# A two-layer conditioned FFN with a mixture of experts: routing by halves, and expert weights split earlier

## The chip, the cores and the metric

One core of one Trainium2 chip. The metric is the device time of one execution in microseconds; the number for a kernel is the median of its runs.

## The reference, cut to what matters

1024 tokens (32 x 32) of width 256, fp32. Layer 0 gathers a 32 x 32 matrix per batch entry, mixes, and runs attention, a gated FFN of width 1024 and a low-rank modulation. Layer 1 has a linear condition with an adapter, and a mixture of experts; `h` below is the condition's output:

```
H = einsum('btd,od->bto', x, W);  h = H + scaled low-rank adapter of x
probs = softmax(h @ router_w.T)                      # 16 experts
top_vals, top_idx = top_k(probs, 4)
top_vals = top_vals / maximum(top_vals.sum(-1), 1e-9)
comb = zeros((N, 16)).at[arange(N)[:, None], top_idx].add(top_vals)
y = einsum('eni,eih->enh', silu(h @ w_gate) * (h @ w_up), w_down)   # width 176
routed = einsum('enh,ne->nh', y, comb)
shared = silu(h @ sh_gate) * (h @ sh_up) @ sh_down                  # width 704
out = x + routed + sigmoid(h @ sh_gate_w) * shared
```

## The kernel before, in words

The order of the work is written out by hand: one instruction list for each of five engines (SyncE, called SP, issues loads; GpSimd is POOL, ScalarE is ACT, VectorE is DVE, TensorE is PE), tied by semaphores.

Products are made nearly fp32-exact by splitting each operand into a rounded high part (`_h`, an ACT copy into fp32r) and a low part (`_l`, value minus high part, mostly a DVE or POOL subtraction), and by three matmuls, high x high, high x low, low x high (`product`, L1318 to L1323). So each weight has to be split before its use. This holds for the experts' gate/up weights `e_gu` (16 experts of 2 x 352 columns per partition) and for their down weights: `dnA`, rows 0 to 127 of the 176, and `dnB`, the 48 rows left, packed twice into 96 partitions.

Stages, in time order. Layer 0's attention ends near 99 us. Its gate/up and down products run to 151; in each step ACT applies Silu and rounds, DVE multiplies and subtracts. Then layer 1's condition (152 to 166): transposes of x1, `x1T_h` on ACT (L776) and `x1T_l` on DVE, products with `w1` and the adapter, then `rows` (ACT, L782), its transposes and `hT_h`, `hT_l` (L787, L1107).

Routing: PE multiplies by the router (`lgT`), ACT copies, PE turns the logits into bank 4. DVE copies them (`lg_sb`, L1112), takes the maximum and subtracts it; ACT takes the exponential (L792); DVE sums, inverts, multiplies, finds the eight largest of each tile of 128 tokens (MAX8, L1122) and their indices (L1125), `hot`, `member` (L1128 to L1131). PE counts (`ranks`, L1566), behind both halves of the first shared product. DVE's `find_slots` (L1132) turns ranks into slot numbers after `s_mul(1)`. POOL then scatters 8 tiles x 4 choices = 32 times 128 token rows to `slots_d` in DRAM (L586), so that each tile of 128 slots belongs to one expert.

Shared expert: six chunks (`shared_gu`, L1579, and `shared_down`, L1596, two chunks behind). For chunk half i ACT does `s_silu`, `s_high`, DVE `s_mul`, `s_low`. The experts' `e_gu` are split in between: `split_high` and `split_low` say which experts in which step i, ACT `expert_high` (L826), DVE `expert_low` (L1201). POOL makes `sgu_l` for chunks 0 to 2 and `sdn_l`. Behind the shared expert DVE adds it to the residual (L1227), ACT rounds and DVE subtracts `dnB` in four groups (L880, L1276), then `dnA` in four groups (L886, L1269); DVE's wait there for 30 of the scatters (`scattered[0]`).

Tile loop (from 234): for 47 slot tiles SP loads `slot_rows` from `slots_d` (after all scatters), PE turns them (L1629), ACT and DVE split them (`e_in_h` L848, `e_in_l` L1234), PE does gate/up with the tile's expert, and so on; `y` is added to `sum_d` in DRAM by POOL's indirect DMA (L597) for 44 of them. PE has eight warm matmuls (L1674) ahead of the loop. At the end the sums are loaded back, added and stored.

POOL's queue in this part: `rw_l`, `rows`' token column (L575), `sgu_l` of chunk 2 (L578), the waits for `filled`, `dest_ready`, `slot_ready`, the 32 scatters, the 44 sends. SP's: loads of `aT`, `w1`, `bm` and `e_gu` (from 101), `dnB` for experts 8 to 15 after `down_mm` 4 (L473), the shared weights, then the rest of `dnB` and `dnA` behind `sgu_mm` 10 and 12.

```
            pool.wait_ge(dest_ready, 1)
            pool.wait_ge(slot_ready, 1)
            for i in range(TILES):
                for k in range(TOPK):
                    pool.indirect_dma_start(slots_d, ...
```

## Time and profile before

| what | us |
|---|---|
| median of 3 runs (lowest, highest) | 358.89 (358.72, 361.26) |
| the profiled execution's own time | 360.06 |
| its span in the profile | 358.3 |
| PE / DVE / ACT / POOL busy | 308.2 / 246.4 / 201.2 / 148.0 |

The span runs from the first to the last instruction of the profile; 1.76 of the profiled execution's own time lie outside it. Times of rows are microseconds from the span's start. A bracket at the end of a timeline row gives the idle time of that engine before the row and what ended it. Durations of instructions that follow each other on one engine overlap a little, since they are pipelined. A high share of busy time says nothing of which engine ends a stage; for that the chain is read.

### The profile page before, as it was taken

The numbers are of one execution on the slowest core, as the hardware profiler recorded it, in microseconds if no ns is written. First come the engines' busy times: TensorE is split into PE (matmuls) and PEld (weight loads), VectorE is DVE, ScalarE is ACT, GpSimd is POOL, SyncE is SP. The second block draws the span as 40 slices with busy tenths as digits, with TensorE's granted clock in tenths as the row PEclk, the third lists the DMA queues.
The fourth block names the chain that finished last, engine by engine and source line by source line (L and its number), as shares of the span: only waits on it lengthen the run. The fifth ranks groups of instructions, "written<-read, shape, count | busy, mean of one in ns | idle before, by whom it ended". The sixth has DMA issues, their size and how long they took to land.

```text
span 358.3 us, 6477 instructions
## 1 busy us (share of the span) xinstructions
PE 308.2 (86%) x2017; PEld 256.7 (72%) x2017; DVE 246.4 (69%) x664; ACT 201.2 (56%) x431; POOL 148.0 (41%) x117
## 2 busy tenths in 40 slices
PE   0699989988979999988989999269999999999860
PEld 0368755545637998978768889049989999999760
DVE  2498668889556447662599789946657667666846
ACT  1366779597655444234647594716666666666500
POOL 6700015136300044100027777704767677677700
PEclk9999999999999999999999999759999999999996
DMA  4389999000459400060014448524787788788794
GB/s 142 100 284 290 294 295 341 4 0 0 119 157 395 153 0 3 0 148 0 2 48 143 134 146 267 184 76 83 126 134 119 129 129 127 120 139 124 123 288 146
DMA packets 46844, 49.36 MB, mean 138 GB/s; under 512 B 5004, under 2 KB 45132, under 8 KB 46812
## 3 DMA queue, kind: packets, MB, share of 16 engines
q1 hardware_dynamic: 38684, 38.71, 35.0%
q0 software_dynamic: 8128, 10.25, 18.8%
q8 instruction: 18, 0.29, 0.3%
q14 instruction: 14, 0.11, 0.1%
HBM read 27.86 MB, written 21.07 MB: 137 GB/s over the span
## 4 chain that ended last, share of the span: by engine, by line
PE 37%; DVE 17%; DMA 16%; issue 11%; POOL 9%; ACT 9%; SPq 0%; POOLq 0%; DVEq 0%; ACTq 0%
PE bank L1322 29%; POOL slots_d L586 8%; DMA sum_d<-y,dest 7%; DMA slot_rows<-slots_d 4%; DMA sums_in<-sum_d 2%; PE bank L1629 2%; DVE kx L991 2%; DVE g_sb L1083 2%; ACT exd L674 2%; ACT up L662 1%; DMA consts<-in_consts 1%; POOL sum_d L597 1%; DMA slots_d<-rows,slot 1%; DMA wgath<-in_cond_w,cond_rows 1%; PE bank L1436 1%
## 5 line engine op out<-in xcount | busy, mean ns | idle before, releaser
L597 POOL DMA_INDIRECT sum_d<-y,dest x44 | 69.2, 1573 | 37.3 <-ACT y L860 16.9
L586 POOL DMA_INDIRECT slots_d<-rows,slot x32 | 36.1, 1128 | 11.6 <-issue 9.4
L1322 PE MATMUL bank<-e_gu_h,e_in_h 128*128 x94 | 35.2, 374 | 0.7 <-DVE e_in_l L1234 0.7
L538 POOL TENSOR_TENSOR ex<-ex,rtotal 128x512 f32<-128x512 f32 x8 | 8.4, 1051 | 55.8 <-DVE rtotal L1012 55.8
L1322 PE MATMUL bank<-e_gu_h,e_in_l 128*128 x94 | 31.0, 330 | 0.0
L1322 PE MATMUL bank<-e_gu_l,e_in_h 128*128 x94 | 31.0, 330 | 0.0
L852 ACT ACTIVATE sil<-bank 128x176 f32<-128x176 f32 x47 | 14.9, 318 | 27.5 <-PE bank L1322 27.5
L1234 DVE TENSOR_TENSOR e_in_l<-bank,e_in_h 128x256 fp32r<-128x256 f32 x47 | 19.9, 424 | 14.3 <-ACT e_in_h L848 14.2
L1240 DVE TENSOR_TENSOR act<-sil,bank 128x128 f32<-128x128 f32 x47 | 13.5, 288 | 21.6 <-ACT sil L852 21.5
L860 ACT ACTIVATE y<-bank,wd 128x256 f32<-128x256 f32 x44 | 20.9, 475 | 7.7 <-PE bank L1666 7.7
L1629 PE MATMUL bank<-consts,slot_rows 128*128 128x128 f32 x94 | 19.2, 289 | 4.2 <-DMA slot_rows<-slots_d 4.0
L1077 DVE TENSOR_TENSOR act_l<-g_sb,act_h 128x512 fp32r<-128x512 f32 x16 | 11.1, 693 | 16.4 <-ACT act_h L762 8.4
L762 ACT ACTIVATE act_h<-g_sb 128x512 fp32r<-128x512 f32 x16 | 10.1, 632 | 21.5 <-DVE g_sb L1083 21.5
L848 ACT ACTIVATE e_in_h<-bank 128x256 fp32r<-128x256 f32 x47 | 17.8, 379 | 6.5 <-PE bank L1629 6.2
L1247 DVE TENSOR_TENSOR actT_l<-bank,actT_h 128x256 fp32r<-128x256 f32 x47 | 19.6, 416 | 0.0
L1322 PEld LDWEIGHTS bank<-e_gu_h,e_in_h 128*128 128x128 f32 x94 | 18.2, 194 | 1.2 <-issue 1.1
L1322 PE MATMUL bank<-wd_h,act_h 128*128 128x256 f32 x64 | 18.3, 285 | 0.5 <-ACT g_sb L768 0.5
L1322 PEld LDWEIGHTS bank<-e_gu_l,e_in_h 128*128 128x128 f32 x94 | 18.4, 195 | 0.0
L1322 PE MATMUL bank<-hT_h,sgu_h 128*128 128x512 f32 x44 | 17.5, 398 | 0.9 <-DVE s_g L1161 0.6
L1322 PEld LDWEIGHTS bank<-e_gu_h,e_in_l 128*128 128x128 f32 x94 | 18.2, 194 | 0.0
L1322 PE MATMUL bank<-wd_l,act_h 128*128 128x256 f32 x64 | 18.1, 283 | 0.0
L1322 PE MATMUL bank<-wd_h,act_l 128*128 128x256 f32 x64 | 18.1, 283 | 0.0
(283 smaller groups left out, 1045.7 us busy)
## 6 DMA issues: line engine op xcount, KB each, us to landing
slot_rows<-slots_d SPq DMA_DIRECT2D x47, 132.5 KB
e_gu<-in_e_gu SPq DMA_DIRECT2D x8, 704.0 KB, 9.7
slots_d<-fill SPq DMA_DIRECT2D x5, 1060.0 KB, 13.6
sum_d<-fill SPq DMA_DIRECT2D x3, 1152.0 KB, 13.2
dnA<-in_e_dn SPq DMA_DIRECT2D x2, 1024.0 KB, 8.2
sums_in<-sum_d SPq DMA_DIRECT2D x2, 1024.0 KB, 7.9
sgu<-in_s_gu SPq DMA_DIRECT2D x10, 128.0 KB, 2.3
res<-in_x SPq DMA_DIRECT2D x2, 512.0 KB, 5.2
```

What stands on the lines that cost most here:

```text
L586: pool.indirect_dma_start(slots_d, bass.IndirectOffsetOnAxis(slot[:, i * TOPK + k:i * TOPK + k + 1], 0), rows[:, i, :], None, bounds_check ...
L597: pool.indirect_dma_start(sum_d[s % SUMS], bass.IndirectOffsetOnAxis(dest[:, s:s + 1], 0), y[:, s % RING, :], None, bounds_check=TOK + P - ...
L762: A(act_h[:, i // 2, half(i % 2)], g_sb[:, i % 3, :], ACT.Copy).then_inc(act_hi, 1)
L848: A(e_in_h[:, s % 2], bank[2 + s % 2][:, 0:D].rearrange("p (k n) -> p k n", k=KC), ACT.Copy).then_inc(r_hi, 1)
L852: A(sil[:, s % 2], bank[s % 2][:, 0:IM], ACT.Silu).then_inc(r_sil, 1)
L860: A(y[:, r, :], bank[6 + s % 2][:, 0:D], ACT.Copy, scale=wd[:, s:s + 1]).then_inc(r_y, 1)
L1077: V.tensor_tensor(act_l[:, f % 2, half(i % 2)], g_sb[:, i % 3, :], act_h[:, f, half(i % 2)].bitcast(F32), ALU.subtract).then_inc(act_lo, 1)
L1234: V.tensor_tensor(e_in_l[:, q], bank[2 + q][:, 0:D].rearrange("p (k n) -> p k n", k=KC), e_in_h[:, q].bitcast(F32), ALU.subtract).then_inc ...
L1240: V.tensor_tensor(act[:, q, 0:P], sil[:, q, 0:P], bank[q][:, IM:IM + P], ALU.mult)
L1247: V.tensor_tensor(actT_l[:, q], bank[4 + q][:, 0:2 * P], actT_h[:, q].bitcast(F32), ALU.subtract).then_inc(r_actT, 1)
L1322: ins = MM(out, a_, b_, start=start and j == 0, stop=stop and j == len(parts) - 1, **kw)
L1629: ins = TR(bank[2 + s % 2][:, P * k:P * k + P], slot_rows[:, s % RING, P * k:P * k + P], I)
```

## The change

Constants: `FIRST` = 2, `OVER_GATE` = 5, `BY_GATE` = 5, `BY_POOL` = 4, `EARLY` = 8.

- Routing on logits, by halves of 4 tiles: PE turns the halves into banks 4 and 5; DVE copies, MAX8 and indices of logits. ACT takes exponentials per tile with the peak as bias and the sum as accumulator output: 16 logits and the top 4, 16 activations, two sign-changed copies of the peaks. Maximum, subtraction, sum, inverse and multiplication of probabilities on DVE go; the normalized weights come from the two sums.
- `ranks` stands on PE between the two halves of the first shared product. `find_slots` and the weights stand on DVE ahead of `s_mul(0)`, behind a wait for both halves of the exponentials. The tile count of an expert is a rounding by a large constant instead of a comparison and a sum. Slots come in two parts, tiles 0 and 1, then the rest; POOL waits for the second part ahead of tile 2.
- ACT rounds experts 5 to 9 behind layer 0's last `act_high`, then, behind `xam_h`, two groups of `dnB` and three experts; the eight others stay among the shared expert's steps. POOL subtracts the first four, DVE the fifth, two groups of `dnB` and three more during layer 1's condition.
- `dnB` for experts 8 to 15 is loaded after the last gate product instead of the last down product. `dnB_hi1` lies over `hot` and `prod` instead of `y`.
- POOL copies the chosen experts into `rows` and no longer makes `sgu_l` of chunk 2, which goes to DVE. POOL subtracts groups 2 and 3 of `dnA` behind its scatters; DVE keeps 0 and 1. The second half of `dnA` has a load semaphore of its own, and ACT waits for `sdn_mm` 4 ahead of all `dnA` roundings.

The diff, without the memory layout and the lists of semaphores; of `expert_high`, `dnB_high`, `expert_low`, `dnB_low`, which are moved, mostly the new place is shown:

```
@@ -33,6 +33,9 @@
+FIRST = 2
+OVER_GATE, BY_GATE, BY_POOL, EARLY = 5, 5, 4, 8
+WHOLE = float(1 << 23)
@@ -343,9 +347,11 @@
-        split_order = [(EXP // 2 + j) % EXP for j in range(EXP)]
-        split_high = {4: (0, 2), 5: (2, 5), 6: (5, 7), 7: (7, 8), 8: (8, 12), 9: (12, 14), 10: (14, 16)}
-        split_low = {4: (0, 2), 5: (2, 4), 6: (4, 6), 7: (6, 7), 8: (7, 9), 9: (9, 11), 10: (11, 13), 11: (13, 16)}
+        split_order = [(OVER_GATE + j) % EXP for j in range(EXP)]
+        split_high = {4: (8, 10), 5: (10, 11), 6: (11, 12), 7: (12, 13), 8: (13, 15), 9: (15, 16)}
+        split_low = {4: (8, 9), 5: (9, 10), 6: (10, 11), 7: (11, 12), 8: (12, 13), 9: (13, 15), 10: (15, 16)}
@@ -461,7 +467,8 @@
-                sp.dma_start(dnA[:, a:b], t["e_dn"][a:b, 0:P, :].rearrange("e p n -> p e n")).then_inc(ld_down, 16)
+                sp.dma_start(dnA[:, a:b], t["e_dn"][a:b, 0:P, :].rearrange("e p n -> p e n")).then_inc(
+                    ld_down if a == 0 else ld_l1, 16)
@@ -470,7 +477,7 @@
-            sp.wait_ge(down_mm, 4)
+            sp.wait_ge(gate_mm, 2 * FC)
@@ -571,21 +578,31 @@
+            for j in range(BY_POOL):
+                e = split_order[j]
+                pool.wait_ge(egu_hi, j + 1)
+                G.tensor_tensor(e_gu_l[:, e], e_gu[:, e], e_gu_h[:, e].bitcast(F32), ALU.subtract).then_inc(l1_lo, 1)
...
-            pool.wait_ge(sgu_hi, 3)
-            G.tensor_tensor(sgu_l[:, 0], sgu[:, 0], sgu_h[:, 0].bitcast(F32), ALU.subtract).then_inc(sh_lo_pool, 1)
+            pool.wait_ge(member_ready, 1)
+            G.tensor_copy(rows[:, :, D + TOPK:D + 2 * TOPK], top_f[:]).then_inc(dest_ready, 1)
...
-            pool.wait_ge(dest_ready, 1)
-            pool.wait_ge(slot_ready, 1)
+            pool.wait_ge(dest_ready, 2)
...
+                if i in (0, FIRST):
+                    pool.wait_ge(slot_ready, 1 if i == 0 else 2)
...
+            for g in (2, 3):
+                pool.wait_ge(egu_hi, EXP + g + 1)
+                G.tensor_tensor(dnA_l[:, 4 * g:4 * g + 4], dnA[:, 4 * g:4 * g + 4], dnA_h[:, 4 * g:4 * g + 4].bitcast(F32),
+                                ALU.subtract).then_inc(sh_lo_pool, 1)
@@ -770,6 +787,23 @@
+            def expert_high(j):
+                e = split_order[j]
+                A(e_gu_h[:, e], e_gu[:, e], ACT.Copy).then_inc(egu_hi, 1)
+            def dnB_high(i):
+                g = dnB_order[i]
+                act_e.wait_ge(ld_dnB[g // 2], 32 if g >= 2 else 128)
+                if i == 1:
+                    act_e.wait_ge(act_lo, 2 * FC)
+                if i >= 2:
+                    act_e.wait_ge(dnB_split, i - 1)
+                A(dnB_hi[i % 2][:], dnB[:, 4 * g:4 * g + 4], ACT.Copy).then_inc(dnB_round, 1)
+            act_e.wait_ge(ld_exp, 16 * 8)
+            for j in range(BY_GATE):
+                expert_high(j)
@@ -777,6 +811,11 @@
+            dnB_high(0)
+            dnB_high(1)
+            act_e.wait_ge(down_mm, 4)
+            for j in range(BY_GATE, EARLY):
+                expert_high(j)
@@ -788,8 +827,15 @@
-            act_e.wait_ge(lgx_ready, 1)
-            A(lgx[:], lgx[:], ACT.Exp).then_inc(lge_ready, 1)
+            for h in range(2):
+                act_e.wait_ge(top_found, h + 1)
+                A(lgm[:, 2, 4 * h:4 * h + 4], top_v[:, 4 * h:4 * h + 4, 0], ACT.Copy, scale=-1.0).then_inc(peak_ready, 1)
+                act_e.wait_ge(peak_ready, h + 1)
+                for i in range(4 * h, 4 * h + 4):
+                    A(lgx[:, i], lg_sb[:, i, 0:EXP], ACT.Exp, bias=lgm[:, 2, i:i + 1], accum_out=lgm[:, 1, i:i + 1])
+                    ins = A(top_e[:, i], top_v[:, i, 0:TOPK], ACT.Exp, bias=lgm[:, 2, i:i + 1],
+                            accum_out=lgm[:, 0, i:i + 1])
+                ins.then_inc(lge_ready, 1)
@@ -821,17 +867,14 @@
+            s_silu(0)
+            s_silu(1)
...
+                if i >= 2:
+                    s_silu(i)
@@ -870,19 +913,12 @@
+            dnB_high(2)
+            dnB_high(3)
+            act_e.wait_ge(sdn_mm, 4)
...
+                if g in (0, 2):
+                    act_e.wait_ge(*((ld_down, 32) if g == 0 else (ld_l1, 64)))
@@ -1101,6 +1137,23 @@
+            def expert_low(j):
+                e = split_order[j]
+                dve.wait_ge(egu_hi, j + 1)
+                V.tensor_tensor(e_gu_l[:, e], e_gu[:, e], e_gu_h[:, e].bitcast(F32), ALU.subtract).then_inc(egu_lo, 1)
+            def dnB_low(i):
+                g = dnB_order[i]
+                dve.wait_ge(dnB_round, i + 1)
+                V.scalar_tensor_tensor(dnB_r[:, 4 * g:4 * g + 4], dnB_hi[i % 2][:].bitcast(F32), K["low_row"][0:2 * IB],
+                                       dnB[:, 4 * g:4 * g + 4], ALU.mult, ALU.add).then_inc(dnB_split, 1)
+            expert_low(BY_POOL)
+            dnB_low(0)
+            dnB_low(1)
+            for j in range(BY_POOL + 1, EARLY):
+                expert_low(j)
@@ -1108,21 +1161,15 @@
-            dve.wait_ge(lg_mm, 1)
-            V.tensor_copy(lg_sb[:].rearrange("p t e -> p (t e)"), bank[4][:, 0:TILES * SEQ]).then_inc(lg_ready, 1)
-            dve.wait_ge(lg_ready, 1)
-            lg = lg_sb[:, :, 0:EXP]
-            link(V.reduce_max(lgm[:, 0, :], lg, AX.X))
-            V.tensor_tensor(lgx[:], lg, spread(lgm[:, 0, :], 2, EXP), ALU.subtract).then_inc(lgx_ready, 1)
-            dve.wait_ge(lge_ready, 1)
-            link(V.reduce_sum(lgm[:, 1, :], lgx[:], AX.X))
-            link(V.reciprocal(lgm[:, 2, :], lgm[:, 1, :]))
-            link(V.tensor_tensor(lgx[:], lgx[:], spread(lgm[:, 2, :], 2, EXP), ALU.mult))
-            for i in range(TILES):
-                ins = V.max(top_v[:, i], lgx[:, i])
-            link(ins)
-            for i in range(TILES):
-                ins = V.max_index(top_i[:, i], top_v[:, i], lgx[:, i])
+            for h in range(2):
+                dve.wait_ge(lg_mm, h + 1)
+                link(V.tensor_copy(lg_sb[:, 4 * h:4 * h + 4].rearrange("p t e -> p (t e)"), bank[4 + h][:, 0:4 * SEQ]))
+                for i in range(4 * h, 4 * h + 4):
+                    ins = V.max(top_v[:, i], lg_sb[:, i, 0:EXP])
+                ins.then_inc(top_found, 1)
+                dve.wait_ge(top_found, h + 1)
+                for i in range(4 * h, 4 * h + 4):
+                    ins = V.max_index(top_i[:, i], top_v[:, i], lg_sb[:, i, 0:EXP])
@@ -1134,15 +1181,17 @@
-                link(V.tensor_tensor(over[:], spread(count, 2, TILES), spread(K["tile_edge"], 1, EXP), ALU.is_gt))
-                link(V.reduce_sum(ntile[:], over[:], AX.X))
+                link(V.tensor_scalar(near[:], count, 1.0 / P, (P / 2 - 0.5) / P, ALU.mult, ALU.add))
+                link(V.tensor_scalar(ntile[:], near[:], WHOLE, -WHOLE, ALU.add, ALU.add))
...
-                link(V.tensor_tensor(prod[:], hot[:], spread(where[:], 2, TOPK), ALU.mult))
-                with nc.allow_low_precision(reason="a slot's number"):
-                    V.reduce_sum(slot[:], prod[:].rearrange("p t k e -> p (t k) e"), AX.X).then_inc(slot_ready, 1)
+                for a, b in ((0, FIRST), (FIRST, TILES)):
+                    link(V.tensor_tensor(prod[:, a:b], hot[:, a:b], spread(where[:, a:b], 2, TOPK), ALU.mult))
+                    with nc.allow_low_precision(reason="a slot's number"):
+                        V.reduce_sum(slot[:, TOPK * a:TOPK * b], prod[:, a:b].rearrange("p t k e -> p (t k) e"),
+                                     AX.X).then_inc(slot_ready, 1)
@@ -1182,24 +1231,19 @@
+            dve.wait_ge(lge_ready, 2)
+            link(V.scalar_tensor_tensor(lgm[:, 3, :], lgm[:, 1, :], 1e-9, lgm[:, 0, :], ALU.mult, ALU.max))
+            link(V.reciprocal(lgm[:, 3, :], lgm[:, 3, :]))
+            dve.wait_ge(h1_ready, 4)
+            V.tensor_tensor(rows[:, :, D:D + TOPK], top_e[:], spread(lgm[:, 3, :], 2, TOPK), ALU.mult)
+            find_slots()
...
-            link(V.reduce_sum(lgm[:, 0, :], top_v[:, :, 0:TOPK], AX.X))
-            link(V.tensor_scalar(lgm[:, 1, :], lgm[:, 0, :], 1e-9, None, ALU.max))
-            link(V.reciprocal(lgm[:, 2, :], lgm[:, 1, :]))
-            dve.wait_ge(h1_ready, 4)
-            V.tensor_tensor(rows[:, :, D:D + TOPK], top_v[:, :, 0:TOPK], spread(lgm[:, 2, :], 2, TOPK), ALU.mult)
-            V.tensor_copy(rows[:, :, D + TOPK:D + 2 * TOPK], top_f[:])
...
-            find_slots()
-            s_mul(2)
...
+            s_gu_low(2)
+            s_mul(2)
...
-            def expert_low(j):
-                e = split_order[j]
-                dve.wait_ge(egu_hi, j + 1)
-                V.tensor_tensor(e_gu_l[:, e], e_gu[:, e], e_gu_h[:, e].bitcast(F32), ALU.subtract).then_inc(egu_lo, 1)
@@ -1220,7 +1264,7 @@
-            dve.wait_ge(lge_ready, 2)
+            dve.wait_ge(lge_ready, 3)
@@ -1269,18 +1313,11 @@
+            dnB_low(2)
+            dnB_low(3)
...
+            dnA_low(0)
+            dnA_low(1)
@@ -1560,8 +1597,9 @@
-                ins = TR(bank[4][:, SEQ * i:SEQ * i + SEQ], lgT[:, P * i:P * i + P], I[0:SEQ, 0:SEQ])
-            ins.then_inc(lg_mm, 1)
+                ins = TR(bank[4 + i // 4][:, SEQ * (i % 4):SEQ * (i % 4) + SEQ], lgT[:, P * i:P * i + P], I[0:SEQ, 0:SEQ])
+                if i % 4 == 3:
+                    ins.then_inc(lg_mm, 1)
@@ -1578,10 +1616,10 @@
-                if f < 3:
-                    pe.wait_ge(sh_lo_pool, (1, 2, 4)[f])
+                if f < 2:
+                    pe.wait_ge(sh_lo_pool, f + 1)
...
-                    pe.wait_ge(sgu_lo_dve, f - 2)
+                    pe.wait_ge(sgu_lo_dve, f - 1)
@@ -1592,6 +1630,8 @@
+                    if i == 0:
+                        ranks()
@@ -1613,8 +1653,6 @@
-                if f == 0:
-                    ranks()
@@ -1674,7 +1712,8 @@
-            pe.wait_ge(egu_lo, EXP)
+            pe.wait_ge(egu_lo, EXP - BY_POOL)
+            pe.wait_ge(l1_lo, 4 + BY_POOL)
@@ -1689,7 +1728,8 @@
-                        pe.wait_ge(dnA_lo, 4)
+                        pe.wait_ge(dnA_lo, 2)
+                        pe.wait_ge(sh_lo_pool, 5)
```

## Rows read from the trace of the kernel before

**Rows 1.** The page's fourth part: the chain that ended last, by line.

```profile
PE bank L1322 29%; POOL slots_d L586 8%; DMA sum_d<-y,dest 7%; DMA slot_rows<-slots_d 4%; DMA sums_in<-sum_d 2%; PE bank L1629 2%; DVE kx L991 2%; DVE g_sb L1083 2%; ACT exd L674 2%; ACT up L662 1%; DMA consts<-in_consts 1%; POOL sum_d L597 1%; DMA slots_d<-rows,slot 1%; DMA wgath<-in_cond_w,cond_rows 1%; PE bank L1436 1%
```

**Rows 2.** The chain in order of time (start us, us, what).

```profile
183.52 1.81 DVE prod L1143
185.35 0.70 DVE slot L1145
...
230.51 3.55 DMA slots_d<-rows,slot
234.13 2.22 DMA slot_rows<-slots_d
...
238.23 2.12 PE bank L1322 x6
```

**Rows 3.** Timeline of POOL (start, us, engine, line, op): first scatter.

```profile
186.98 1.20 POOL L586 DMA_INDIRECT slots_d<-rows,slot  x1 [2.21 <-DVE slot L1145]
```

**Rows 4.** Timeline of PE at the shared expert's start and end.

```profile
173.31 0.50 PE L1322 MATMUL bank<-hT_h,sgu_h 128*128 128x512 f32 x1
...
179.80 0.23 PE L1570 MATMUL bank<-member,before_b 128*128 128x128 bf16 x1 [0.75 <-DVE member L1131]
...
180.48 0.47 PE L1322 MATMUL bank<-hT_h,sgu_h 128*128 128x512 f32 x1
...
230.56 3.57 PE L1674 MATMUL bank<-causal_b,ident_b 128*128 128x512 bf16 x8 [6.63 <-DMA slots_d<-rows,slot]
```

**Rows 5.** Timeline of DVE: routing, then ahead of the tile loop.

```profile
173.42 0.42 DVE L1112 COPY lg_sb<-bank 128x256 f32<-128x256 f32 x1 [3.02 <-PE bank L1563]
...
175.75 0.71 DVE L1122 MAX8 top_v<-lgx 128x8 f32<-128x16 f32 x8
...
222.35 3.23 DVE L1227 SCALAR_TENSOR_TENSOR res<-bank,sgate,res 128x256 f32<-128x256 f32 x8
225.49 4.98 DVE L1276 SCALAR_TENSOR_TENSOR dnB_r<-dnB_hi,consts,dnB 96x1024 fp32r<-96x1024 f32 x4
230.45 4.63 DVE L1269 TENSOR_TENSOR dnA_l<-dnA,dnA_h 128x1024 fp32r<-128x1024 f32 x4
```

**Rows 6.** Timeline of ACT, 152 to 233.

```profile
152.67 2.07 ACT L776 ACTIVATE x1T_h<-bank 128x512 fp32r<-128x512 f32 x4 [4.83 <-PE bank L1531]
...
164.25 2.76 ACT L782 ACTIVATE rows<-bank 128x512 f32<-128x512 f32 x4 [5.12 <-PE bank L1322]
...
176.15 0.22 ACT L793 ACTIVATE sgate<-lg_sb 128x8 f32<-128x8 f32 x1
176.38 1.28 ACT L802 ACT_TABLE_LOAD   x1
...
229.02 3.88 ACT L886 ACTIVATE dnA_h<-dnA 128x1024 fp32r<-128x1024 f32 x4
```

**Rows 7.** Timeline of ACT, 20 to 22: activations with an accumulator output.

```profile
20.86 0.21 ACT L616 ACTIVATION_READ_ACCUMULATOR hnorm<-bank 128x1 f32 x1
20.95 0.40 ACT L616 ACTIVATE hnorm<-bank 128x256 f32<-128x256 f32 x1
```

**Rows 8.** Timeline of DVE and of POOL, 133 to 137.

```profile
133.25 0.69 DVE L1077 TENSOR_TENSOR act_l<-g_sb,act_h 128x512 fp32r<-128x512 f32 x1 [1.68 <-PE bank L1322]
133.86 2.88 DVE L1083 TENSOR_TENSOR g_sb<-g_sb,up 128x512 f32<-128x512 f32 x1
...
133.26 2.93 POOL L564 TENSOR_TENSOR sdn_l<-sdn,sdn_h 128x1024 fp32r<-128x1024 f32 x1 [2.24 <-ACT sdn_h L749]
```

**Rows 9.** Stretches: us, busy PE, PEld, DVE, ACT, POOL, granted clock, DMA share, GB/s.

```profile
106.00:107.00 1.00, 1.00 (x4) 0.75 (x3) 0.55 (x1) 0.41 (x1) 0.00 (x0) 0.50 1.00 366
228.00:230.00 2.00, 0.00 (x0) 0.00 (x0) 2.00 (x2) 1.94 (x3) 1.70 (x2) 0.67 0.43 140
```

**Rows 10.** Groups by form: busy us, mean ns, idle before.

```profile
L1201 DVE TENSOR_TENSOR e_gu_l<-e_gu,e_gu_h 128x704 fp32r<-128x704 f32 x16 | 14.1, 884 | 0.1
...
L826 ACT ACTIVATE e_gu_h<-e_gu 128x704 fp32r<-128x704 f32 x16 | 12.3, 788 | 0.0
```

49 lines of the change are left out of this document (13 added, 36 removed).

## The prediction, made before the change was run

> **What bounds the kernel now.** I read the shares of the chain that ended last, then that chain in order of time, then the timelines of the engines beside it. The shares [rows 1] name PE's products first and POOL's scatters `slots_d` (L586) second, 8%. In order of time [rows 2] the chain goes from DVE's slot numbers (done at 185.35 + 0.70 = 186.05) to POOL, whose first scatter starts 0.93 later [rows 3] and whose last is issued at 230.51, 31 pitches of 1.40 on; it lands at 234.06, the first `slot_rows` load takes 2.22, and the first gate/up product of the tile loop starts at 238.23. The tile loop is PE's and is not edited. So one number decides: T, the start of that product, now 238.23. Two other queues have to be through by then. PE ends the shared expert at 230.56 - 6.63 = 223.93 [rows 4], and behind it DVE adds the shared part (to 225.5), splits dnB (4.98 for four) and dnA (4.63 for four), until 235.1 [rows 5]. ACT ends its last dnA rounding at 232.9 [rows 6]. DVE is thus only 2.4 us ahead of the first `e_in_l`, which started some 0.7 before T: the slack under the scatters is small.
>
> **Work moved into layer 1's condition.** ACT gets five expert roundings ahead of `x1T_h`: 5 x 0.79 = 3.9 at most [rows 10], in an idle stretch of 4.83 before 152.67 [rows 6]. It gets two dnB roundings and three experts ahead of `rows`: at about 1.0 and 0.7 each, 4.1, in an idle stretch of 5.12 before 164.25. Both fit; the second with 1.0 to spare, and if dnB's load (issued some 9 us earlier than now) came late, that spare would be lost first: 0 to +1. DVE gets four lows (0.88 each) and two dnB lows (1.25 each), 6.0, from the end of `xam_l` to `hT_l` at 167.9, where it has 8 idle: nothing. POOL gets four lows of 704 columns: 2.93 for 1024 [rows 8] gives at most 2.0 each, 8.1, from the first rounding (about 148.6) to 156.7. DVE's operations until then read PSUM and one tile of SBUF; `xam_l`, with two inputs in SBUF, comes after 158. I take nothing, bounds 0 and +1.
>
> **Routing.** DVE loses what stands between the logits' copy (ends 173.84) and the first MAX8 (175.75) [rows 5], 1.9, and may begin with the first half up to 0.7 earlier; `member`, read by PE from 179.80, is ready near 177.4. But the slots now stand behind a wait for both halves of the exponentials on ACT (`lge_ready` 2), so ACT sets them. ACT: the copy of the first peaks at 173.4, a table load of 1.28, then 16 activations with accumulator output. For one of them the row of 8 columns says 0.22 [rows 6], and with the overlap of [rows 7] (an activation follows 0.09 after the accumulator's read has started, the read 0.1 before the activation ends) a pair costs 0.21: 3.4 in all, and 0.35 for the second copy. Done at 178.7. Without overlap a pair costs 0.22 + 0.21 = 0.43, done at 182.2; the other bound is a table loaded ahead of the copy, 178.0. I take 178.7, since that is how the chip ran such pairs [rows 7]. Then ten small DVE steps (0.17 to 0.32 with their links, 2.4 in sum; `prod` and `slot` now for two tiles only, and the 1.81 of `prod` [rows 2] was a 0.7 operation, as `s_g` of the same size is, under a POOL subtraction that the change takes away). First slots at 181.1 against 186.05: the scatters start 5.0 earlier. They keep their 1.40 pitch in the sum; with half of the expert lows gone from DVE it may sink to 1.30, 3 us more, which is of use only if nothing else is late.
>
> The Trainium skill (ScalarE: Activation LUTs, the table-load gate) puts a table load at about 2.7 us. The row has 1.28 [rows 6] and decides; with 2.7 the slots would come 1.4 later and the first Silu 4.3 later.
>
> **What the shared expert pays.** `ranks` now stands between the two halves of the first product. PE starts that at 173.31 [rows 4], 12 products at 0.23 end at 176.05, it waits for `member` until 177.4 and does the second half to 180.9. Then it needs `s_mul(0)`, which now stands behind the slots and behind ACT's exponentials, sigmoid and two more table loads: 178.7 + 1.28 + 0.22 + 1.28 + 0.6 = 182.0, plus 0.7 of DVE: the second chunk starts at 182.9 against 180.48 [rows 4]. 2.4 late; it wins back two waits of 0.7 and 0.4 later, since DVE has eight expert lows less, and must do one more `sgu_l`. I take an end of the shared expert at 225.5, +1.6 (bounds +1 and +5, the latter with 182.2 above).
>
> **What is late next.** The scatter path gives 238.23 - 5.0 = 233.2. ACT: dnB 2 and 3 once loaded, four dnA roundings at 0.97; the loads are issued behind a shared product and come up to 1.6 later; done near 231.4, so T would be 232.5. DVE: the adds end 1.6 behind PE's end, 227.2; two dnB lows to 229.7; dnA low 0 to 230.8, low 1 to 232.0; then `e_in_l`, T = 232.7. But POOL now does dnA lows 2 and 3, once its scatters are out (near 227) and ACT has rounded group 2 (229 to 231). What happens when both engines subtract between tiles of SBUF is to be seen in [rows 8]: DVE's `g_sb`, 0.69 alone, started at 133.86 under POOL's `sdn_l` and took 2.88, to 0.55 behind POOL's end at 136.19; and POOL had first waited for DVE's `act_l`. So if POOL asks while DVE does low 0, it goes next: 2.3 of waiting for low 1, T = 235.1. POOL's second one then runs to 237, ahead of its use two tiles later. That is my forecast: T = 235.1, -3.1.
>
> The Trainium skill (SBUF — State Buffer, "Who interferes with whom") says that DVE with two SBUF inputs and a GpSimd instruction that reads SBUF exclude each other for the whole instruction, and that issue order decides who waits; by it the price hangs on who asks first, and is 0, one or two POOL operations. The trace agrees with the exclusion.
>
> The clock: it was 0.67 in 228 to 230 [rows 9], 4.7 after PE's last product, and 0.50 at T. PE's idle time is broken up now (warm products near 226.5, transposes near 232), but it was also 0.50 at 106 to 107 [rows 9], after only 3 us of few products. So I expect the half clock at T again and no gain; if it held, the first product would take about 1.0 instead of 2.12 [rows 2], the second about 0.8 less, 1.8 in all.
>
> **Sum.** The profiled execution took 360.06 (span 358.3): 360.06 - 3.1 = 357.0. It lies 1.17 above the median of the runs, 358.89, so I forecast 355.8.
>
> **Rivals.** (a) Two POOL operations first: if ACT rounds group 2 before 229.7, POOL asks under DVE's dnB low, and low 1 waits for both: 2.5 more, T = 237.6, time 358.3. For it: dnB and dnA may have landed early; against: they are issued behind a later product. Chance 0.22. (b) No collision, DVE first with both: T = 233.2, time 353.9, with the clock held 352.1. For it: ACT late by 1 us does it. Chance 0.25. (c) The other side, slower: ACT's exponentials cost 0.43 a pair. The slots come at 184.6, still 1.5 earlier than now, but the shared expert ends 3.5 later than forecast, and with the extra `sgu_l` (0.7) then on its path at 229.7. The work queued on DVE behind it takes 9.6 to T, as in the forecast (1.7 adds, 2.5 dnB, 4.7 dnA with the lock, 0.7 `e_in_l`): T = 239.3, time 360.0. It decides as soon as the shared expert ends after 228.6, 4.7 later than before. For it: so small an activation stands nowhere in the trace with an accumulator output; against: [rows 7]. Chance 0.13. (d) The half clock already in the routing stage, where PE idles 1.4 and 2.0: some 2 us of the gain go, 357.8. Chance 0.10. The forecast has 0.30.
>
> **Chances.** A measurement of this kernel can tell about 1%, 3.6 us. Faster by more, under 355.3: nearly all of (b), and half of the forecast's spread of 1.5 either way, as the loop's own stalls for `slot_rows` may fall otherwise: 0.24 + 0.13, and the scatters' shorter pitch with it, 0.40. Slower by more, over 362.5: part of (c) and what I have not seen, 0.08. Within 1%: 0.52. The range reaches from (b) with the clock to (c): 352.0 to 360.5.
>
> **What would show it.** Right: first scatter near 182; `ranks` on PE near 177.5; the chain through DVE's or POOL's `dnA_l` ahead of the first `e_in_l` instead of through the scatters; a DVE `dnA_l` of 3 us or more beside a POOL one; first gate/up product near 235. Wrong: scatters later than 184, accumulator pairs over 0.3, a chain still through all of `slots_d`, or a shared expert ending past 228.

## The result, and the profile after

| what | us |
|---|---|
| before, median (lowest to highest, 8 runs) | 360.13 (358.72 to 361.81) |
| after, median (lowest to highest, 8 runs) | 356.69 (356.23 to 357.80) |
| ratio, 95% interval | 0.9908 (0.9882 to 0.9933) |
| profiled execution of after, and its span | 356.85, 355.0 |
| first gate/up product of the tile loop, T: before, forecast, after | 238.23, 235.1, 236.24 |

In this set of runs the change makes the kernel about 1% faster; a second set of runs of both kernels (c_after below) gave 0.9986 and does not tell it from no gain. The forecast was a time of 355.8, against 356.69 measured, and it had the size nearly right, 357.0/360.06 = 0.9915. But of the 3.1 that it placed ahead of T only 1.99 are there. The other 1.3 of the profiled execution's 3.3 of span came later: 0.49 from T to the first send, 0.49 in the tile loop, 0.33 behind it. And of the reasons ahead of T, several were wrong.

The chain of after in order of time (start, us, what), against [rows 2]. DVE's slots and POOL's scatters are gone from it. It goes from ACT's exponentials over PE's shared expert to a load of `dnB`, and over ACT's queue to the loop.

```profile
179.86 1.28 ACT L839
181.38 1.28 ACT L848
182.68 0.61 ACT s_g L848
183.31 0.70 DVE s_g L1210
184.14 35.08 PE bank L1359 x180
...
221.31 8.03 DMA dnB<-in_e_dn
...
230.33 1.04 ACT dnB_hi L801
231.37 3.79 ACT dnA_h L922 x4
235.80 0.43 DVE e_in_l L1278
236.24 2.12 PE bank L1359 x6
```

ACT's timeline in the routing stage, against [rows 6, 7]:

```profile
173.62 1.28 ACT L835 ACT_TABLE_LOAD   x1
174.92 0.31 ACT L835 ACTIVATE lgx<-lg_sb,lgm 128x16 f32<-128x16 f32 x1
175.13 0.18 ACT L835 ACTIVATION_READ_ACCUMULATOR lgx<-lg_sb,lgm 128x1 f32 x1
175.23 0.28 ACT L836 ACTIVATE top_e<-top_v,lgm 128x4 f32<-128x4 f32 x1
...
175.51 0.29 ACT L835 ACTIVATE lgx<-lg_sb,lgm 128x16 f32<-128x16 f32 x1
...
179.65 0.19 ACT L836 ACTIVATION_READ_ACCUMULATOR top_e<-top_v,lgm 128x1 f32 x1
```

The overlap is the one of [rows 7] (a read starts 0.1 before its activation ends, the next activation 0.09 after the read's start), but an activation with a bias takes 0.28 to 0.31, not 0.22. From 174.92 to 175.51 are two pairs (an activation and its read): a pitch of 0.29 a pair instead of 0.21. Sixteen pairs end at 179.84; the forecast had 178.7.

PE's timeline at its two waits, against [rows 4]: `ranks` comes as forecast (177.4), the second chunk 1.2 later than forecast (182.9).

```profile
177.46 0.23 PE L1608 MATMUL bank<-member,before_b 128*128 128x128 bf16 x1 [1.18 <-DVE member L1178]
...
184.14 0.47 PE L1359 MATMUL bank<-hT_h,sgu_h 128*128 128x512 f32 x1 [3.19 <-DVE s_g L1210]
```

POOL's timeline, first scatter (against [rows 3]), last scatter, and its two `dnA` subtractions:

```profile
183.14 1.07 POOL L598 DMA_INDIRECT slots_d<-rows,slot  x1 [5.46 <-DVE slot L1193]
...
225.13 0.98 POOL L598 DMA_INDIRECT slots_d<-rows,slot  x1 [0.31 <-issue]
234.29 5.45 POOL L604 TENSOR_TENSOR dnA_l<-dnA,dnA_h 128x1024 fp32r<-128x1024 f32 x2 [8.18 <-ACT dnA_h L922]
```

The scatters start 3.84 earlier, not 5.0; the last is issued 5.38 earlier, since the pitch fell to (225.13 - 183.14)/31 = 1.35.

Stretches (us, busy PE, PEld, DVE, ACT, POOL, granted clock, DMA share, GB/s), against [rows 9]:

```profile
182.00:184.00 2.00, 0.00 (x0) 0.00 (x0) 1.91 (x5) 1.75 (x3) 0.86 (x1) 1.00 0.48 131
184.00:185.00 1.00, 0.86 (x3) 0.75 (x4) 0.90 (x2) 0.97 (x2) 0.69 (x2) 0.77 0.27 98
185.00:187.00 2.00, 2.00 (x6) 1.54 (x6) 1.59 (x3) 0.78 (x2) 1.54 (x2) 0.50 0.25 91
187.00:189.00 2.00, 2.00 (x8) 1.62 (x7) 0.00 (x0) 0.24 (x1) 1.55 (x2) 0.76 0.34 127
...
220.00:230.00 10.00, 8.52 (x70) 7.99 (x69) 6.19 (x15) 2.02 (x4) 4.89 (x5) 1.00 1.01 326
...
236.00:239.00 3.00, 2.76 (x10) 2.70 (x11) 0.47 (x3) 0.43 (x2) 3.00 (x2) 0.50 0.00 0
```

PE idles through all of 182 to 184, and right behind that its clock is at the lower of its two levels (1.2 of 2.4 GHz) for some 3 us; six products stand in 185 to 187, where 190 to 192, with the clock back at 1.00, holds eleven. The shared expert ends at 227.83, 3.9 later than before. In 220 to 230 the DMA engines are full (1.01).

ACT and DVE ahead of the loop, against [rows 5, 6]. Before, ACT's last two `dnB` roundings waited for DVE:

```profile
226.86 2.25 ACT L880 ACTIVATE dnB_hi<-dnB 96x1024 fp32r<-96x1024 f32 x2 [1.78 <-DVE dnB_r L1276]
```

After, the two that are left wait for the load:

```profile
229.36 2.01 ACT L801 ACTIVATE dnB_hi<-dnB 96x1024 fp32r<-96x1024 f32 x2 [6.28 <-DMA dnB<-in_e_dn]
231.28 3.88 ACT L922 ACTIVATE dnA_h<-dnA 128x1024 fp32r<-128x1024 f32 x4
```

```profile
230.45 2.48 DVE L1149 SCALAR_TENSOR_TENSOR dnB_r<-dnB_hi,consts,dnB 96x1024 fp32r<-96x1024 f32 x2 [1.43 <-ACT dnB_hi L801]
232.85 2.35 DVE L1313 TENSOR_TENSOR dnA_l<-dnA,dnA_h 128x1024 fp32r<-128x1024 f32 x2
235.46 0.76 DVE L1278 TENSOR_TENSOR e_in_l<-bank,e_in_h 128x256 fp32r<-128x256 f32 x2 [0.26 <-ACT e_in_h L891]
```

SP's timeline, the last loads and the first of the loop; before, two of them stood so:

```profile
215.32 0.39 SPq L464 DMA_DIRECT2D dnA<-in_e_dn  x1
...
234.13 1.77 SPq L498 DMA_DIRECT2D slot_rows<-slots_d  x4
```

After:

```profile
219.23 0.39 SPq L470 DMA_DIRECT2D dnA<-in_e_dn  x1
219.66 2.71 SPq L476 DMA_DIRECT2D dnB<-in_e_dn  x4
222.41 0.53 SPq L470 DMA_DIRECT2D dnA<-in_e_dn  x1
230.75 1.77 SPq L505 DMA_DIRECT2D slot_rows<-slots_d  x4
```

ACT waits 6.28 for `dnB`, then has six roundings ahead of `e_in_h`. DVE's two `dnA_l` take 2.35, undisturbed: POOL asked only at 234.29, behind ACT's third `dnA` rounding. What the forecast's sum for T hung on, a DVE subtraction held by POOL, did not happen ahead of T. Behind T it did, in small: DVE's first `pick` starts at 239.12 and takes 0.64 instead of 0.21, until POOL's second subtraction ends (239.74).

### The profile page after: what moved, and what is told of

Read it like the earlier page. It is cut to its first block, busy times and chain, and to the rows that moved or that the text cites. A ratio compares the mean times of both kernels' runs of the same rounds, so it can differ in the third digit from the quotient of the medians.

```text
span 355.0 us, 6509 instructions
## 1 busy us (share of the span) xinstructions
PE 306.8 (86%) x2017; PEld 257.1 (72%) x2017; DVE 239.6 (67%) x655; ACT 205.2 (58%) x464; POOL 156.2 (44%) x123
## 4 chain that ended last, share of the span: by engine, by line
PE 47%; DMA 16%; DVE 14%; ACT 12%; issue 7%; POOL 2%; SPq 1%; POOLq 0%; DVEq 0%; ACTq 0%
PE bank L1359 39%; DMA sum_d<-y,dest 6%; DMA slot_rows<-slots_d 3%; DMA sums_in<-sum_d 2%; DMA dnB<-in_e_dn 2%; DVE kx L1027 2%; PE bank L1667 2%; POOL sum_d L614 2%; DVE g_sb L1119 2%; ACT exd L691 2%; ACT up L679 1%; DMA consts<-in_consts 1%; ACT dnA_h L922 1%; DMA wgath<-in_cond_w,cond_rows 1%; PE bank L1473 1%
## 5 line engine op out<-in xcount | busy, mean ns | idle before, releaser
L598 POOL DMA_INDIRECT slots_d<-rows,slot x32 | 33.5, 1048 | 14.9 <-issue 9.5
L1359 PE MATMUL bank<-dnA_h,actT_h 128*128 x47 | 17.3, 368 | 0.9 <-DVE actT_l L1291 0.9
```

The lines of the kernel that those rows point to most:

```text
L598: pool.indirect_dma_start(slots_d, bass.IndirectOffsetOnAxis(slot[:, i * TOPK + k:i * TOPK + k + 1], 0), rows[:, i, :], None, bounds_check ...
L1359: ins = MM(out, a_, b_, start=start and j == 0, stop=stop and j == len(parts) - 1, **kw)
```

## The experiments

The time of one kernel spreads by a few us from execution to execution, and two traces of the kernel after put that into the tile loop. So each kernel is read by two meters: its ratio to the kernel before, with an interval of some 0.4% either way, and, from its trace, the time from the first shared product (S) to the first gate/up product of the loop (T). The edit reaches from layer 1's condition to T, but S itself did not move (173.31, 173.26); over all these traces it lies between 173.04 and 174.43, also where the code ahead of it is the same. "To first send" is from T to POOL's first send, "loop" from there to its last.

| kernel | ratio (95%) | median | T - S | to first send | loop |
|---|---|---|---|---|---|
| before | | 360.13 | 64.92 | 7.98 | 91.16 |
| after | 0.9908 (0.9882 to 0.9933) | 356.69 | 62.98 | 7.49 | 90.67 |
| c_after | 0.9986 (0.9949 to 1.0023) | 358.57 | 62.79 | 7.59 | 93.01 |
| split_only | 1.0043 (1.0014 to 1.0071) | 360.48 | 64.72 | 7.78 | 91.32 |
| route_only | 0.9976 (0.9942 to 1.0010) | 357.89 | 62.69 | 7.68 | 89.26 |
| exp1 | 0.9905 (0.9868 to 0.9941) | 355.29 | 59.92 | 7.69 | 90.96 |
| warm | 0.9852 (0.9791 to 0.9912) | 356.15 | 60.90 | 8.54 | 91.70 |
| sig_late | 0.9900 (0.9850 to 0.9950) | 357.62 | 63.67 | 7.98 | 91.09 |
| loads | 0.9941 (0.9901 to 0.9981) | 357.22 | 62.02 | 7.68 | 90.07 |
| late_dnA | 0.9896 (0.9845 to 0.9947) | 357.52 | 61.40 | 8.51 | 92.90 |
| best | 0.9904 (0.9868 to 0.9940) | 357.06 | 59.83 | 8.01 | 93.00 |
| best_warm | 0.9851 (0.9812 to 0.9889) | 355.12 | 60.30 | 7.77 | 91.69 |
| warm_loop | 0.9874 (0.9813 to 0.9934) | 357.46 | 62.33 | 7.59 | 90.26 |
| dnA_dve | 0.9908 (0.9874 to 0.9943) | 356.04 | 59.89 | 8.55 | 90.30 |

Four groups of runs shared a chip and the runs of before: c_after to exp1 (before 359.12), warm to late_dnA (360.10), best to warm_loop (360.33), dnA_dve (359.55). Only the first has the kernel after beside it as a control, so ratios are compared within a group.

**c_after: the kernel after, unchanged, as a control.**

> The changed kernel once more, as the yardstick for the runs beside it. A ratio to the kernel before of 0.991 (0.988 to 0.993), first gate/up product of the tile loop near 236.2.

T - S repeats to 0.2 (warm_loop, which is the kernel after up to the warm products ahead of the loop, has 62.33, so three traces spread by 0.65), but the loop is 2.3 longer than in the first profile of the same kernel, and the ratio is 0.9986, with an interval that does not meet that of the first measurement. So the gain of the whole change is told apart from none in one set of runs and not in the other; differences of 1 us between kernels can be read from T - S, not from the medians, and those under 0.7 from neither.

**split_only: the early splits alone, with the old routing.** The routing, `find_slots` and `ranks` stand as before; the eight experts, two `dnB` groups, POOL's `dnA` and the second load semaphore are as after.

```
+            for j in range(BY_GATE):
+                expert_high(j)
...
+            dnB_high(0)
+            dnB_high(1)
...
+            expert_low(BY_POOL)
+            dnB_low(0)
+            dnB_low(1)
```

> The kernel before with only the early splits, the dnB load ahead and POOL's dnA lows, routing as before. Theory (the gain comes from the routing, since the scatters end the stage): first scatter near 187 as before, shared expert ends at 223 to 224, first gate/up product at 237 to 238.3, ratio 0.997 to 1.000. Rival (the gain comes from the work moved out of the shared expert's stage): first gate/up product 2 us earlier or more, ratio 0.991 to 0.994.

T - S is 64.72, 0.2 less than before, as the theory had it; the ratio of 1.0043 lies above both expected ranges, as the control's does. The chain still goes through POOL's last scatter (issued at 230.33) and the first `slot_rows` load (233.96). Eight experts and two `dnB` groups moved out of the stage ahead of the loop buy nothing while the scatters set T.

**route_only: the new routing without the early experts.** All sixteen experts are split among the shared expert's steps again, all low parts on DVE. The two early `dnB` groups, their earlier load and POOL's `dnA` stay as in after.

```
-            for j in range(BY_GATE):
-                expert_high(j)
...
-        split_high = {4: (8, 10), 5: (10, 11), 6: (11, 12), 7: (12, 13), 8: (13, 15), 9: (15, 16)}
+        split_high = {4: (0, 2), 5: (2, 5), 6: (5, 7), 7: (7, 8), 8: (8, 12), 9: (12, 14), 10: (14, 16)}
```

> The changed kernel with its eight early experts split inside the shared expert's steps again (all on DVE), the rest unchanged. Theory: DVE has about 13 us of idle time there, the shared expert ends within 0.7 us of 227.8 and the first gate/up product comes within 1 us of 236.2, ratio 0.990 to 0.995. Rival (with eight lows more DVE falls behind PE): the shared expert ends 2 us later or more, ratio 0.997 or above.

T - S is 62.69, the same as after (the ratio, 0.9976, is above the expected range; the control's, 0.9986, is too). So the eight experts moved early add nothing, and with split_only the gain ahead of T needs the routing by halves. Whether the routing alone would make all of it is not shown: without the early `dnB` groups ACT would have eight roundings ahead of `e_in_h` instead of six, and that kernel was not run.

**exp1: the same routing with two exponentials a half instead of eight pairs.** DVE subtracts the peaks and sums.

```
-                for i in range(4 * h, 4 * h + 4):
-                    A(lgx[:, i], lg_sb[:, i, 0:EXP], ACT.Exp, bias=lgm[:, 2, i:i + 1], accum_out=lgm[:, 1, i:i + 1])
...
+                A(lgx[:, 4 * h:4 * h + 4], lgx[:, 4 * h:4 * h + 4], ACT.Exp)
+                A(top_e[:, 4 * h:4 * h + 4], top_e[:, 4 * h:4 * h + 4], ACT.Exp).then_inc(lge_ready, 1)
```

> The changed kernel with two exponentials per half instead of eight with accumulator outputs; DVE subtracts the peaks and sums. Theory (ACT's exponentials and table loads make PE wait 3.2 us ahead of the second shared chunk, and the clock falls behind that): exponentials done near 177 instead of 179.8, the wait falls to under 1 us, no half clock near 185, shared expert ends near 224.5 instead of 227.8, loads of dnB and dnA and with them the first gate/up product 3 us earlier, ratio 0.981 to 0.985. Rival (the tile loop's start is set by the scatters or by POOL's and DVE's dnA lows, not by what follows the shared expert): the start moves by less than 1 us, ratio 0.988 to 0.991.

ACT's timeline of exp1 (its S is 174.17, 0.9 later than after's), in the routing stage and ahead of the loop:

```profile
176.37 0.20 ACT L833 ACTIVATE top_e<-top_e 128x16 f32<-128x16 f32 x1
...
227.31 2.00 ACT L801 ACTIVATE dnB_hi<-dnB 96x1024 fp32r<-96x1024 f32 x2 [6.16 <-DMA dnB<-in_e_dn]
```

The exponentials are through at 176.57, 2.40 after S instead of 6.58. PE has no wait ahead of its second chunk, SP issues the first `dnA` load at 217.30 instead of 219.23, `dnB` is there at 227.3 instead of 229.4, and T - S falls by 3.0, to 59.92. That is the wait alone. PE waits 1.62 ahead of `ranks` instead of 1.18, and nothing ahead of the second chunk instead of 3.19, 2.75 less in all, and the shared expert ends 51.73 after S instead of 54.57, 2.84 less. The clock was not saved, against the theory; its fall only came earlier:

```profile
180.00:182.00 2.00, 2.00 (x6) 1.55 (x5) 1.81 (x7) 0.01 (x1) 0.00 (x0) 0.50 0.01 4
```

So the slow exponentials, through PE's wait, are what the change paid for its routing. The chain still goes over the `dnB` load and ACT's six roundings, but the next path is close: SP's first `slot_rows` load is issued at 229.76, and before, T came 4.10 behind that load (238.23 - 234.13), which makes 233.86 by the scatters against the 234.09 of exp1. The ratio, 0.9905, is the one that the rival had; beside 0.9986 for the control in the same group it gives 0.8%.

**warm: twelve products of no use in PE's wait.** Their output is written to a bank that is free and is never read.

```
                     if i == 0:
                         ranks()
+                    if i == 1:
+                        for _ in range(12):
+                            MM(bank[3][:, :], ident_b[:], spread(causal_b[:], 1, HEADS), start=True, stop=True)
```

> The changed kernel with twelve idle bf16 products of 512 columns in PE's wait ahead of the second shared chunk (their result is overwritten). Theory (the half clock from 184.5 to 188 costs the shared expert 1.6 us, and its end sets the late loads): clock stays 1.00 there, shared expert ends 1.6 earlier, from the first shared product to the first gate/up product 61.3 instead of 62.9. Rival (what follows is set by the scatters): that stretch stays within 0.3 of 62.9.

PE's timeline of warm, then a stretch:

```profile
180.96 2.76 PE L1637 MATMUL bank<-causal_b,ident_b 128*128 128x512 bf16 x12
...
184.31 0.47 PE L1359 MATMUL bank<-hT_h,sgu_h 128*128 128x512 f32 x1 [0.59 <-DVE s_g L1210]
```

```profile
185.00:187.00 2.00, 2.00 (x11) 1.65 (x10) 1.76 (x3) 0.95 (x2) 1.70 (x2) 1.00 0.35 125
```

The second chunk starts no earlier (184.31), the clock stays at 1.00 (eleven products in 185 to 187 instead of six), the shared expert ends 52.93 after S (226.37) instead of 54.57, and T - S falls by 2.1 against the first profile of after, by 1.9 against the control. The lower clock alone is thus worth 1.6 at the shared expert's end. But from T to the first send it takes 8.54 instead of 7.49 and 7.59: the clock behind T is at 0.50 for 5 us in warm (234 to 239) and for 3 in after (236 to 239). From S to the first send warm is 69.44 against 70.47 and 70.38, so 0.9 to 1.0 of its gain reaches the sends, where exp1 (67.61) keeps 2.8.

**sig_late: the sigmoid moved behind ACT's work of the shared expert.** That takes 1.49 (a table load and 0.21) from between the exponentials and the first Silu.

```
-            A(sgate[:], lg_sb[:, :, EXP], ACT.Sigmoid).then_inc(lge_ready, 1)
...
                 for j in split[1:]:
                     expert_high(j)
+            A(sgate[:], lg_sb[:, :, EXP], ACT.Sigmoid).then_inc(lge_ready, 1)
```

> The changed kernel with the shared gate's sigmoid, and so its table load, moved behind ACT's last shared step. Theory: the first Silu comes 1.5 earlier, PE's wait falls from 3.2 to 1.7, the clock stays up (1.6 more): the stretch from first shared product to first gate/up product falls from 62.9 to about 59.9. If the clock falls all the same, 61.4. Rival (scatters or port lock set the start): unchanged within 0.3.

PE still waits 3.05, and T - S is 0.7 longer; the theory failed. DVE's timeline of sig_late shows why; the Silu is there at 182.75, as ACT's timeline has it, and `s_g` starts at 184.17:

```profile
183.70 0.55 DVE L1193 TENSOR_REDUCE slot<-prod 128x24 int32<-128x384 f32 x1
184.17 1.27 DVE L1210 TENSOR_TENSOR s_g<-s_g,bank 128x512 f32<-128x512 f32 x2
```

The twelve small steps of `find_slots` and the weights take DVE 3.4 from the last exponential on (180.87 to 184.25), and `s_mul(0)` stands behind them. In after these steps end at 183.25 and the Silu, behind the sigmoid and two table loads, at 183.29. Taking one of two equal paths away moves next to nothing. The clock then stayed low longer (0.50 from 184 to 190), beside which the 0.7 stands, hardly more than the spread of T - S.

**loads: both `dnB` loads ahead of the first half of `dnA` on SP.**

```
-            load_dnA(0, 8)
             load_dnB(2, 4)
             load_dnB(6, 8)
+            load_dnA(0, 8)
```

> The changed kernel with the four late dnB loads issued ahead of the first dnA half instead of behind it, no other edit. Theory (ACT's queue waits for dnB, then rounds dnB and dnA one after the other): dnB lands 3 us or more earlier, ACT's dnB roundings start near 225 instead of 229.4, and the tile loop starts 1.9 earlier, if dnA has landed by 229.4; stretch 61.0. Rival (the stage is full of transfers, and the last of them, dnA, sets the start either way): dnB lands earlier, dnA later, stretch within 0.5 of 62.9.

ACT's timeline of loads:

```profile
224.64 2.01 ACT L801 ACTIVATE dnB_hi<-dnB 96x1024 fp32r<-96x1024 f32 x2 [1.82 <-DMA dnB<-in_e_dn]
...
232.06 2.01 ACT L922 ACTIVATE dnA_h<-dnA 128x1024 fp32r<-128x1024 f32 x2 [1.11 <-DMA dnA<-in_e_dn]
```

`dnB` comes 4.7 earlier, but `dnA`'s halves are then waited for, and ACT is through with it only 1.1 earlier: T - S falls by 0.8 to 1.0, half of what the theory had. Here the order among the loads only chose which one was late.

**late_dnA: the first tile's split ahead of the last roundings.** ACT does `e_in_h` of tile 0 behind `dnA` group 1, DVE `e_in_l` behind its first subtraction.

```
+                if g == 1:
+                    keep_in(0)
-            keep_in(0)
...
             dnA_low(0)
-            dnA_low(1)
             low_in(0)
+            dnA_low(1)
```

> The changed kernel with the first tile's input split placed between the dnA groups: ACT's e_in_h behind its second dnA rounding, DVE's e_in_l ahead of its second dnA subtraction. Theory (ACT's and DVE's queues hold the first tile back, not the scatters): stretch 61.6 instead of 62.9, limited by DVE; the first down product waits up to 0.5 for POOL. Rival (POOL's dnA subtractions hold the port and delay DVE): the e_in_l comes no earlier, stretch unchanged, and DVE's second dnA subtraction shows 3 us or more.

DVE's timeline of late_dnA:

```profile
233.03 1.22 DVE L1314 TENSOR_TENSOR dnA_l<-dnA,dnA_h 128x1024 fp32r<-128x1024 f32 x1
234.25 0.42 DVE L1279 TENSOR_TENSOR e_in_l<-bank,e_in_h 128x256 fp32r<-128x256 f32 x1
234.59 1.21 DVE L1314 TENSOR_TENSOR dnA_l<-dnA,dnA_h 128x1024 fp32r<-128x1024 f32 x1
```

T - S falls by 1.4 to 1.6, to 61.40: in after it was ACT's and DVE's queues that held tile 0, not `slot_rows`. The start of the loop gives 1.0 of it back (8.51 to the first send); as in warm, the clock is 0.50 there for longer, through all of 234 to 240.

**best, best_warm, warm_loop: the parts together, and the clock at the loop's start.** best is exp1 with loads and late_dnA. best_warm is best with 12 instead of 8 warm products ahead of the loop and 6 more behind the first transposes; warm_loop is after with these.

```
-            for i in range(WARM):
+            for i in range(12):
                 MM(bank[0][:, :], ident_b[:], spread(causal_b[:], 1, HEADS), start=True, stop=True)
             turn_in(0)
             turn_in(1)
+            for i in range(6):
+                MM(bank[0][:, :], ident_b[:], spread(causal_b[:], 1, HEADS), start=True, stop=True)
```

> Two exponentials per half, dnB loads ahead of dnA's and the first tile's split between the dnA groups, together. Theory (each removed one queue ahead of the first tile): in exp1 the first slot_rows were turned 57.8 after the first shared product and the gate/up product came 59.9 after; with ACT and DVE out of the way it comes 1.1 to 1.3 behind the turn, 59.0; the scatters' landing is the bound again. Ratio 0.980 to 0.985. Rival (dnA's load still binds): 59.9 as in exp1.

> best with twelve instead of eight warm products ahead of the first transposes and six more behind the second, ahead of the first gate/up product. Theory: PE's clock does not fall around the start, the first gate/up product takes 1.0 instead of 2.1 and POOL's first send comes about 6 behind it instead of 7.7: 1.5 us less than best, ratio 0.976 to 0.981. Rival: the products delay the first transposes or the first gate/up product by what they save, ratio as best.

> The changed kernel with the same extra warm products around the start of the tile loop and nothing else. Theory: the start stays 62.9 behind the first shared product or comes up to 0.3 later, the clock is 1.00 from there on, the first send comes 6 behind it instead of 7.5: ratio 0.004 below that of the changed kernel. Rival: no change in the distance to the first send.

best gains nothing over exp1 (59.83 against 59.92), and its ratio (0.9904) and best_warm's (0.9851) both stay above the ranges expected of them: once ACT's and DVE's queues are out of the way, the scatters' landing sets T again (ACT waits 2.34 for tile 0 to be turned). In best_warm and warm_loop the clock is 1.00 from T on, and the first gate/up product takes about 1.0 instead of 2.1; yet the first send comes 7.77 and 7.59 after T, as without them. So the gain by the clock that the forecast put at 1.8 does not reach the sends. What stood in the way in warm_loop is in its rows of DVE and of PE:

```profile
238.27 1.65 DVE L1298 SCALAR_TENSOR_TENSOR pick<-slot_rows,who_f 128x4 f32<-128x4 f32 x1
```

```profile
240.48 0.42 PE L1359 MATMUL bank<-e_gu_h,e_in_h 128*128 x1 [1.34 <-DVE e_in_l L1278]
```

DVE's `pick` (0.21 alone) ends with POOL's second `dnA_l` (239.90), the `e_in_l` behind it is late, and PE waits 1.34. In best_warm it is less:

```profile
239.87 0.38 PE L1361 MATMUL bank<-dnA_h,actT_h 128*128 x1 [0.70 <-POOL dnA_l L604]
```

```profile
236.40 0.77 DVE L1300 SCALAR_TENSOR_TENSOR pick<-slot_rows,who_f 128x4 f32<-128x4 f32 x1
...
238.52 0.98 DVE L1300 SCALAR_TENSOR_TENSOR pick<-slot_rows,who_f 128x4 f32<-128x4 f32 x1
```

PE's first down product waits 0.70 for POOL's second `dnA_l`. And DVE's `pick` takes 0.77 and 0.98 and ends at 237.17 and 239.50: POOL's two subtractions end at 237.1 and 239.5. That is the exclusion of [rows 8], in a new place.

best_warm also shows the routing stage of exp1 at full clock: behind the same wait of 1.62 ahead of `ranks` it stands at 1.00, where best has 0.50 and dnA_dve 0.59:

```profile
180.00:182.00 2.00, 2.00 (x10) 1.46 (x8) 1.83 (x7) 0.00 (x0) 0.00 (x0) 1.00 0.01 4
```

Its code up to there is that of best, so of two executions of the same work one lost its clock and one did not; why stays open. best_warm's shared expert ends 51.10 after S, best's 52.39, and T is not earlier for it, as the scatters set it.

**dnA_dve: best_warm with POOL's two `dnA` groups given back to DVE.**

```
-            for g in (2, 3):
-                pool.wait_ge(egu_hi, EXP + g + 1)
-                G.tensor_tensor(dnA_l[:, 4 * g:4 * g + 4], dnA[:, 4 * g:4 * g + 4], dnA_h[:, 4 * g:4 * g + 4].bitcast(F32),
...
                     low_in(s + 1)
+                if s == 0:
+                    dnA_low(2)
+                    dnA_low(3)
                 mul(s)
```

> All of best_warm, but POOL no longer subtracts dnA's groups 2 and 3; DVE does (1.2 each, behind e_in_l of the second tile). In best_warm PE waited 0.70 ahead of its first down product (239.87) for POOL's second dnA_l, whose two took 2.7 and 2.4 instead of DVE's 1.2. Theory (POOL's two subtractions hold back the start of the loop): PE's wait falls to under 0.2, and from the first gate/up product to the first send it is 7.1 instead of 7.77; the time is 0.7 shorter than best_warm's, ratio 0.983. Rival (DVE's queue takes back what POOL gave): DVE's two subtractions, 2.4 in sum, stand ahead of act, and turn_act and the down product come up to 1.5 later: 8.5 or more, ratio 0.987.

DVE's timeline of dnA_dve, then PE's:

```profile
235.98 2.35 DVE L1310 TENSOR_TENSOR dnA_l<-dnA,dnA_h 128x1024 fp32r<-128x1024 f32 x2
```

```profile
238.84 0.30 PE L1691 MATMUL bank<-consts,act 128*128 128x128 f32 x1 [1.40 <-DVE act L1282]
```

The rival was right as to the first send: PE's wait for POOL is gone, but 1.40 of waiting for DVE's `act` is in its place, and the first send comes 8.55 after T. So giving two of the `dnA` groups to POOL, exclusion and all, costs no more than leaving them on DVE; T - S is the same (59.89, 60.30).

The lowest ratios of all are those of best_warm and warm, 0.985, but their intervals overlap those of exp1, sig_late and others; warm's twelve products together with exp1 were not tried.

## Why the prediction was right, and where it was wrong

- **Work moved into layer 1's condition, taken as nothing: held in its place.** ACT's five roundings took 3.50 (forecast 3.9) and left 1.42 idle ahead of `x1T_h`, the second batch left 1.17 ahead of `rows`; S did not move (173.31, 173.26). But route_only shows that the experts' share of this buys nothing either; the share of `dnB` was not tried by itself.
- **`ranks` near 177.4: right** (177.46).
- **The exponential pair: mis-sized.** 0.21 was taken from the row of 8 columns without a bias; it measured 0.29. The exponentials end 1.1 late and the scatters start 3.8 instead of 5.0 earlier. The bound of 0.43 held.
- **The shorter pitch: right as a possibility.** 1.35 instead of 1.40 gave 1.5 back, so the last scatter is issued 5.38 earlier, near the 5.0 of the sum, for another reason.
- **The shared expert's end, 225.5: wrong.** It came at 227.83. PE waits 3.19, then works at the lower clock: rival (d), to which I gave 0.10, came true in the routing stage, where the forecast put the price of the clock at nothing. warm prices the clock at 1.6; the 0.7 that is left of the 2.3 is less than the second chunk came late by (184.14 instead of 182.9). In the forecast I looked only at the clock around T.
- **"DVE first, POOL goes next, 2.3 of waiting", T = 235.1: the step that failed.** It assumed ACT's group 2 at 229 to 231; it was rounded at about 234.2. `dnB` and `dnA` are issued behind a shared product; the forecast moved them "up to 1.6 later", but the first `dnA` load left SP at 219.23 instead of 215.32, 3.9 later. Nor did the forecast give the `dnB` load a duration: before, the slowest of the eight took 7.1 and ACT's last two `dnB` roundings (226.86) waited for DVE and not for it; now the last took 8.03 and ended last. ACT's end near 231.4, less six roundings, is a start near 225.5; it started at 229.36, and POOL asked 0.91 before the end of DVE's two subtractions, too late to hold either. The order of (b) came true and no exclusion fell on DVE ahead of T, yet T was not (b)'s 233.2, because ACT's six roundings now ended last. T at 236.24 came from a chain I had priced as done near 231.4.
- **The scatter path, 233.2: missed too.** POOL's last scatter was issued 5.38 earlier, but SP's first `slot_rows` load, which waits for it, only 3.38 earlier (230.75 against 234.13): 5.62 behind the scatter's issue, where it was 3.62 before. The path alone would have given 238.23 - 3.38 = 234.85. It was not last in after; in best it is.
- **The half clock at T: right** (0.50 in 236 to 239). That holding the full clock would give 1.8 was wrong: in warm_loop it is 1.00 and the first send comes no earlier behind T, since DVE's `pick`, held by POOL, takes 1.65 and PE waits 1.34 behind it.

That the total came out near is luck, since misses of both signs met: 1.1 less ahead of T, 1.3 more behind it, and two traces of one kernel can differ by more than that (the loop of c_after is 2.3 longer). The part behind T I neither predicted nor can explain by a step of the change.

The Trainium skill (SBUF — State Buffer, "Who interferes with whom") puts the choice of who waits on issue order. By that rule, the traces agree: in after POOL asked 0.91 before DVE's pair ended and its own took 5.45, in loads 0.21 before and 4.75, so 4.54 behind DVE's end in both; in best_warm POOL was at work first and DVE's `pick` ended with it. What the forecast had wrong were the times of asking. The Trainium skill (ScalarE: Activation LUTs, the table-load gate) gives about 2.7 for a table load together with a drain, which the forecast set against the load's row alone; all three loads of after's routing stage took 1.28, the next activation started 0.02 at most behind each, so no drain shows, and the measurement decides.

## What to carry to other kernels

When a critical path is shortened, work out the new time of every queue that fed the old end, from the event that issues it: here loads behind a shared product moved by as much as that product, and a load that nobody had waited for ended last. A wait of PE costs itself and what the clock may then take; a few products of no use in the wait gave back the clock (warm, -2.1 at T, of which about 1 reached the sends), a shorter feeding chain gave back the wait (exp1, -3.0 and 2.8). Of two equal paths, removing one (sig_late) or hastening one (loads) gives little; measure a stage by its own span in the trace when the whole time spreads by more than the stage can give.
